# An attention and feed-forward layer on one core: TensorE's steady phases in another order

## The edit

In the steady phases, TensorE's queue is ordered anew. With D for a down tile, P for two pairs of scores, V for a value group, O for the output projection and T for the transposes of its result, part 1 was `D0 D1 O P01 D2 T D3 D4 P23 V0 D5 P45 V1 D6 P67 V2 D7` and becomes `D0 D1 D2 P01 O D3 T P23 D4 V0 P45 V1 D5 P67 D6 D7 V2`. Part 2 began with half of the transposes of the coming chunk, V3 and the other half; it begins with V3 and then both halves, behind both waits. VectorE makes split 3 of h ahead of adding the projected output, where it stood behind it.

```
@@ -893,8 +893,8 @@
                         dve.tensor_tensor(y, bank[:, 0:D], y, ALU.add).then_inc(S["y_quarter_ready"], 1)
                     return
                 split_h(down, 2)
+                split_h(down, 3)
                 add_o(prev, AB_BANKS)
-                split_h(down, 3)
                 x2_lo(prev, AB_BANKS)
                 if nxt is not None:
                     stats_of(nxt)
@@ -1276,19 +1276,25 @@
 
                 down_tile(0)
                 down_tile(1)
-                project_o(prev, AB_BANKS)
+                down_tile(2)
                 pair_scores(core, 0)
                 pair_scores(core, 1)
-                down_tile(2)
+                project_o(prev, AB_BANKS)
+                down_tile(3)
                 turn_x2(prev, AB_BANKS)
-                down_tile(3)
+                pair_scores(core, 2)
+                pair_scores(core, 3)
                 down_tile(4)
-                for j in range(1, QT):
-
-                    pair_scores(core, 2 * j)
-                    pair_scores(core, 2 * j + 1)
-                    values(core, j - 1)
-                    down_tile(4 + j)
+                values(core, 0)
+                pair_scores(core, 4)
+                pair_scores(core, 5)
+                values(core, 1)
+                down_tile(5)
+                pair_scores(core, 6)
+                pair_scores(core, 7)
+                down_tile(6)
+                down_tile(7)
+                values(core, 2)
 
             def part2(tail, front, up, new_batch):
                 def up_tiles(*fs):
@@ -1304,9 +1310,9 @@
                     up_tiles(*range(FT))
                     return
                 pe.wait_ge(S["exp_ready"], upto(tail, NP, NP - 1))
-                turn_x(front, TURNED, 0)
                 values(tail, 3)
                 pe.wait_ge(S["exp_ready"], upto(tail, NP, NP))
+                turn_x(front, TURNED, 0)
                 turn_x(front, TURNED, 1)
                 up_tiles(0, 1)
                 project_q(front, PROJ)
```

## The program it belongs to

```
q    = layernorm(x) @ Wq.T;   k, v = layernorm(ctx) @ Wkv.T          # x (4, 1024, 256), ctx (4, 77, 256)
attn = softmax(q k^T / 4)                                             # 16 heads of 16, over 77 keys
x    = x + (attn v) @ Wo.T + bo
h    = silu(x @ W1.T + b1)                                            # 1024 wide
x    = x + h @ W2.T + b2
```

## Baseline

| | before |
|---|---|
| time, median of 3 runs | 354.96 us (354.44 to 355.59) |
| time of the profiled execution | 355.2 us |
| its span | 353.4 us |
| TensorE busy | 346.2 us (98%) |
| VectorE busy | 241.6 us (68%) |
| ScalarE busy | 177.5 us (50%) |
| GpSimd busy | 76.4 us (22%) |
| TensorE's share of the chain of waits | 94% |
| output of h's lo part, line 760 (VectorE) | 1225 ns each |

### Profiler output for the unedited kernel

How to read it: one execution, slowest core, us unless ns; L and a number is a source line. 1 busy time by engine, 2 the same in 40 slices (tenths; PEclk the granted TensorE clock), 3 DMA queues, 4 the chain that set the end, 5 groups by cost and what they waited for, 6 DMA issues and landing times.

```text
span 353.4 us, 5718 instructions
## 1 busy us (share of the span) xinstructions
PE 346.2 (98%) x2246; PEld 270.3 (76%) x2246; DVE 241.6 (68%) x422; ACT 177.5 (50%) x232; POOL 76.4 (22%) x61
## 2 busy tenths in 40 slices
PE   7999899999999999999999999999999999999997
PEld 7874356889578975889668876789668885799896
DVE  4996668689558885589647885688656872683451
ACT  6568575545564355645464445644545537431320
POOL 7439615200330008200240006300150020002000
PEclk9999999999999999999999999999999999999999
DMA  7860420462055211570144310570243500520101
GB/s 243 321 265 24 159 79 21 89 183 65 19 130 152 76 59 40 122 210 29 52 117 156 84 63 34 122 205 12 77 102 128 126 4 33 124 34 2 59 2 59
DMA packets 24842, 34.30 MB, mean 97 GB/s; under 512 B 5187, under 2 KB 13943, under 8 KB 24559
## 3 DMA queue, kind: packets, MB, share of 16 engines
q1 hardware_dynamic: 23776, 32.56, 31.5%
q10 hardware_dynamic: 1039, 1.37, 1.2%
HBM read 7.93 MB, written 4.19 MB: 34 GB/s over the span
## 4 chain that ended last, share of the span: by engine, by line
PE 94%; DVE 3%; POOL 1%; issue 1%; ACT 0%; POOLq 0%
PE ps L1250 26%; PE ps L1100 25%; PE ps L1114 9%; PE ps L950 8%; PE ps L1127 7%; PE ps L977 5%; PE ps L984 5%; PE ps L1067 5%; PE ps L1267 2%; DVE neg_max L702 1%; PE ps L1019 1%; DVE neg_max L819 1%; PE ps L1085 0%; POOL rstd L403 0%; DVE xn L684 0%
## 5 line engine op out<-in xcount | busy, mean ns | idle before, releaser
L551 ACT ACTIVATE probs<-ps 77x1024 f32<-77x1024 f32 x64 | 62.2, 1017 | 57.2 <-PE ps L1067 53.6
L1250 PE MATMUL ps<-w_hi,h_hi 128*128 128x256 f32 x240 | 70.9, 296 | 0.0
L610 ACT ACTIVATE h_full<-ps,par 128x512 f32<-128x512 f32 x64 | 43.5, 688 | 52.9 <-PE ps L1100 52.7
L1250 PE MATMUL ps<-w_hi,h_lo 128*128 128x256 f32 x240 | 67.6, 282 | 0.0
L1250 PE MATMUL ps<-w_lo,h_hi 128*128 128x256 f32 x240 | 67.6, 282 | 0.0
L1250 PEld LDWEIGHTS ps<-w_hi,h_hi 128*128 128x128 f32 x240 | 45.2, 188 | 17.6 <-issue 15.5
L702 DVE TENSOR_REDUCE neg_max<-ps 128x8 fp32r<-128x616 f32 x56 | 42.3, 793 | 7.8 <-PE ps L984 7.8
L1250 PEld LDWEIGHTS ps<-w_lo,h_hi 128*128 128x128 f32 x240 | 45.2, 188 | 0.1
L1250 PEld LDWEIGHTS ps<-w_hi,h_lo 128*128 128x128 f32 x240 | 45.2, 188 | 0.0
L1100 PE MATMUL ps<-x2t_hi,w_hi 128*128 128x512 f32 x128 | 40.7, 399 | 0.2 <-issue 0.2
L1100 PE MATMUL ps<-x2t_lo,w_hi 128*128 128x512 f32 x128 | 40.1, 394 | 0.0
(11 more groups left out here) (110 smaller groups left out, 535.2 us busy)
## 6 DMA issues: line engine op xcount, KB each, us to landing
q_stack<-qt_hi SPq DMA_DIRECT2D x32, 256.0 KB, 2.4
x<-in_x SPq DMA_DIRECT2D x8, 512.0 KB, 3.2
q_stack<-qt_lo SPq DMA_DIRECT2D x16, 256.0 KB, 4.9
out<-x SPq DMA_DIRECT2D x7, 512.0 KB, 2.8
h_full<-o_raw SPq DMA_DIRECT2D x14, 128.0 KB, 2.6
h_full<-max_inv SPq DMA_DIRECT2D x7, 256.0 KB, 4.9
h_lo<-o_raw SPq DMA_DIRECT2D x12, 128.0 KB, 3.4
h_lo<-max_inv SPq DMA_DIRECT2D x6, 256.0 KB, 5.0
```

The costliest lines, as they stand in the source:

```text
L551: act.activation(probs[0:NK, g % PTR, :, :], PAIR[g % 2][0:NK], ACT.Exp, scale=SCALE).then_inc(S["exp_ready"], 1)
L610: act.activation(h_full[:, f, :], BANK[CD[f % 2]], ACT.Silu, bias=par[:, B1 + f:B1 + f + 1]).then_inc(S["h_full_ready"], 1)
L1250: last = pe.matmul(BANK[CD[s]][:, q * D:(q + 1) * D], h[a][:, f, (2 * s + q) * P:(2 * s + q + 1) * P], w2[w][:, f, :], start=(f == 0 and q ...
```

## Forecast, written ahead of the run

The prediction took TensorE, busy for 98% of the span, to bound the kernel. It added 11.1 us of waits to 355.0 us and took off 2.1 us for fewer matmul changes: 364.0 us, range 360.5 to 366.5.

## Timing with the edit

New time over old: 1.0371, so slower.

| | before | after |
|---|---|---|
| time, median of 4 executions | 354.98 us (354.44 to 355.59) | 367.92 us (367.62 to 369.17) |
| time of the profiled execution | 355.2 us | 367.87 us |
| its span | 353.4 us | 366.1 us |
| TensorE busy | 346.2 us (98%) | 348.6 us (95%) |
| VectorE busy | 241.6 us (68%) | 242.1 us (66%) |

The change makes the kernel slower: the ratio of the times is 1.0371, with a 95% interval of 1.0355 to 1.0387.

The account below looks back on a forecast made before the run.

Parts of the forecast that it names:

- TensorE bounds the steady phases, so an added wait lengthens the time: In the steady phases, TensorE is busy 98% of the span with no queue gap, so added waits lengthen the time.
- The third down tile waits for the second split in each of six phases, 1.85 us each, 11.1 us: At the third down tile, TensorE stands still from 160.95 to 162.8 us, about 1.85 us, in six phases: 11.1 us.
- The new order saves 0.35 us a phase by some three fewer changes between kinds of matmul, 2.1 us in all: Per phase, some three fewer matmul-kind changes at 0.1 to 0.2 us each save 0.35 us; 2 us in all.
- The later waits keep some slack: Exponentials, saved value groups and the coming chunk's transposes keep some slack, though input load and normalisation start about 3 us later.
- The sum, 355.0 + 11.1 - 2.1 = 364.0: Whole kernel: the time before plus the added waits less the saved changes gives 364.0 us, range 360.5 to 366.5.

## Looking back

### Why the prediction missed: the direction and the main wait were right, the clock was left out

The main cause of the measured outcome, 354.98 to 367.92 us, is a wait that the new order brings into each of the six full phases. The third down tile was moved ahead of the output projection, and VectorE's second split of h, which it needs, ends 4.7 us into the phase, while the two down tiles before it last under 3 us. TensorE then stands idle 1.7 us each time, 10.4 us in all. With the third tile alone moved in the old kernel, the same 10.4 us of waits came and the time was 367.31 us, against 354.77 for the kernel before beside it; with the changed kernel left as it is but for that split made earlier, it was 356.03 us; with the projection alone put back ahead of the third tile, 355.26 us. The forecast was 364.0 us, between 360.5 and 366.5.

Point by point:

- **TensorE bounds the steady phases, so an added wait lengthens the time.** Right. The other engines' work hardly changed (VectorE was busy 241.6 us before and 242.1 after), and the span grew by the waits and what follows from them.
- **The third down tile waits for the second split in each of six phases, 1.85 us each, 11.1 us.** The wait was right in place and number, and nearly in size. A changed phase at full clock lasts 41.92 us, and the same order with the wait removed (the split made early and the projected output added ahead of the fourth split) 39.96 us: 1.96 us a phase, 11.8 us in all. The part that was missed is mostly the restart: the first matmul behind the wait takes 0.22 us to the next start instead of 0.12.
- **The new order saves 0.35 us a phase by some three fewer changes between kinds of matmul, 2.1 us in all.** Right in direction, a little too large: 40.23 - 39.96 = 0.27 us, 1.6 us in all. The down tiles lost two of their five slow first steps, worth 0.11 us; the rest came in the output projection and the value groups. The kernel with the wait removed in that way took 353.68 us, 0.35% less than the one before.
- **The later waits keep some slack.** Right in the changed kernel, whose only new wait is that of the third tile. It is narrow, though: with TensorE's wait taken away and VectorE's new order kept, a phase took 40.30 us and the saving of the new order was gone (356.03 us). The transposes of the projected rows began 0.3 us late in each phase, and with VectorE's old order put back as well the saving was there (353.68 us).
- **The sum, 355.0 + 11.1 - 2.1 = 364.0.** This is the step that failed: it priced the idle time at its own length and left out, without a reason, what TensorE's clock does behind it. With the two terms above at their measured size the sum is 355.0 + 11.8 - 1.6 = 365.2 us, inside the range forecast (360.5 to 366.5); the clock took the time out of it. Behind two of the six waits the granted clock fell to 0.50, its 1.2 GHz level, matmuls of the down tiles took 0.21 us from start to start instead of 0.12, and each of these phases lasted 1.46 us longer. With the same wait filled by 16 transposes whose results nothing uses, the clock stayed at 1.00 in four executions of four and the time was 365.54 us, 2.4 us below the 367.92 of the changed kernel.

The whole account, in the profiled executions: 6 x 1.96 for the wait, 6 x 0.27 off for the order, 2 x 1.46 for the clock, and 0.4 us that the changed kernel's first phases happened to start earlier: 11.8 - 1.6 + 2.9 - 0.4 = 12.7 us, as the spans show (353.4 to 366.1).

### What to carry to other kernels

Where one engine's queue has no gap, moving a piece of work earlier is only safe up to the end of what feeds it: take that end from the other engine's timeline, measured from the phase start, and compare it with the new place before anything else. If the new order is wanted, move the producer too; in VectorE's queue here the split stood behind 2 us of work and a hand-over to ScalarE that it didn't need. And price an idle time of TensorE at more than its length: here it cost the restart, 0.1 us, and at times a stretch at half clock behind it, 1.46 us. Whether the clock falls couldn't be foretold from the length of the idle time, so it belongs in the range of a forecast and not only in its middle.

### What the runs showed of the hardware

Behind idle times of 1.72 to 1.73 us the granted clock fell to 0.50 at times: after 1.72 us idle at 164 to 165.8 us it was 0.67 from 166 to 168, 0.50 from 168 to 170 and 0.97 from 170 to 172. Before the wait TensorE had been busy without a gap at clock 1.00. The Trainium skill states in TensorE: Matmul & The Clock Gate, section What's actually happening, that the clock is set by how busy the array has been recently. The filled wait, with clock 1.00 in all of four executions, agrees.

The length of the wait does not decide it alone. The changed kernel's mean clock was 0.991, 0.986, 0.991 and 0.991 in its four executions; the kernel with only the third tile moved has the same six waits of 1.73 us, and its clock was 1.000 in three executions of four and 0.995 in one. Nor does a drop need these waits: in one execution of ten of the kernel with the split made early, the clock was 0.50 from 46 to 49 us, in work that no kernel here changed. The last idle time ahead of it was 0.82 us, until 43 us, and the kernel before kept a clock of 1.00 behind the same one. Why the changed kernel's drops come so regularly was not settled.
